# A first mixture of experts in plain fp32: weights and x on two DMA queues, transposed activations in two banks

**Profile.** One profiled execution on the slowest core, in us unless ns is written; L12 is line 12 of the kernel. 1 busy time (PEld: TensorE's weight loads), 2 busy tenths in 40 slices (PEclk: granted clock), 3 DMA queues, 4 the chain that ended last, 5 costly groups with the idle time before them and its releaser, 6 DMA issues.

```text
span 271.7 us, 5526 instructions; the slowest of 8 cores (256.0 to 271.7 us)
## 1 busy us (share of the span) xinstructions
PE 241.9 (89%) x1855; PEld 213.9 (79%) x1855; DVE 186.6 (69%) x483; ACT 146.0 (54%) x497; POOL 139.3 (51%) x279
## 2 busy tenths in 40 slices
PE   7867989998999889979799999997998696999992
PEld 7757878477988788868688888886797584999992
DVE  3695835719999899996733686789638946335574
ACT  2361024689889788985732467755537145333240
POOL 2093943810115888787387348898004502992150
PEclk9995999999999999997855899999669889999999
DMA  5949900301446430151339221131010106300001
GB/s 132 250 106 241 279 24 0 117 1 27 120 100 153 144 82 10 22 105 21 99 57 359 71 60 25 36 74 46 4 26 15 39 0 192 120 0 2 0 2 41
DMA packets 35372, 21.75 MB, mean 80 GB/s; under 512 B 16720, under 2 KB 34320, under 8 KB 35344
## 3 DMA queue, kind: packets, MB, share of 16 engines
q1 hardware_dynamic: 35344, 21.40, 29.6%
HBM read 20.07 MB, written 1.31 MB: 79 GB/s over the span
## 4 chain that ended last, share of the span: by engine, by line
PE 39%; ACT 7%; DVE 7%; issue 2%; DVEq 0%; ACTq 0%
PE bank L102 11%; PE bank L1355 4%; PE bank L659 3%; DVE u_eo L1207 3%; PE bank L1380 3%; PE bank L782 2%; PE bank L774 2%; PE bank L1365 2%; PE bank L1327 2%; PE bank L735 2%; ACT F L798 1%; ACT Y L807 1%; DVE x L435 1%; PE bank L1321 1%; PE bank L763 1%
## 5 line engine op out<-in xcount | busy, mean ns | idle before, releaser
L854 DVE SCALAR_TENSOR_TENSOR conv<-bank,conv_taps,conv 128x254 f32<-128x254 f32 (+2 forms) x128 | 54.9, 474 | 9.4 <-ACT conv L931 7.3
L1022 PE MATMUL bank<-hT,projections_or_mlp 128*128 128x256 f32 x192 | 45.4, 380 | 0.0
L1022 PEld LDWEIGHTS bank<-hT,projections_or_mlp 128*128 128x128 f32 x192 | 35.3, 190 | 4.4 <-issue 0.2
L1126 POOL TENSOR_TENSOR Yb<-Yb,outer 128x60 f32<-128x60 f32 (+24 forms) x104 | 32.1, 308 | 8.1
L1123 POOL TENSOR_TENSOR outer<-Lb,Yb 128x60 f32<-128x60 f32 (+24 forms) x82 | 23.5, 286 | 17.3 <-DVE Yb L1126 7.2
L659 PE MATMUL bank<-ident 128*128 128x128 f32 x166 | 25.4, 310 | 3.1 <-POOL ident L1651 2.0
L659 PEld LDWEIGHTS bank<-ident 128*128 128x128 f32 x166 | 23.2, 220 | 3.9 <-POOL ident L1651 2.0
L931 ACT ACTIVATE conv<-bank,conv_taps 128x256 f32<-128x256 f32 x48 | 20.5, 491 | 9.9 <-PE bank L1022 9.9
L545 POOL TENSOR_TENSOR hidden_lo<-hc,hidden_hi 128x512 fp32r<-128x512 f32 x8 | 10.3, 1288 | 18.7 <-ACT hidden_hi L481 18.6
L1686 POOL TENSOR_TENSOR conv<-conv,hc 128x512 f32<-128x512 f32 x6 | 7.6, 1271 | 21.4 <-DVE conv L854 21.4
L435 DVE SCALAR_TENSOR_TENSOR x<-bank,comb,x 128x256 f32<-128x256 f32 x32 | 13.3, 475 | 5.2 <-PE bank L102 5.1
(11 more groups left out here) (255 smaller groups left out, 715.7 us busy)
## 6 DMA issues: line engine op xcount, KB each, us to landing
experts_or_gates<-in_Wa_dram SPq DMA_DIRECT2D x16, 128.0 KB, 3.7
experts_or_gates<-in_Wb_dram SPq DMA_DIRECT2D x8, 256.0 KB, 4.8
projections_or_mlp<-in_wq_dram SPq DMA_DIRECT2D x8, 256.0 KB, 3.5
projections_or_mlp<-in_wk_dram SPq DMA_DIRECT2D x8, 256.0 KB, 4.2
projections_or_mlp<-in_wv_dram SPq DMA_DIRECT2D x8, 256.0 KB, 5.0
wo<-in_wo_dram SPq DMA_DIRECT2D x8, 256.0 KB, 3.0
Lb<-l_dram SPq DMA_DIRECT2D x12, 128.0 KB, 2.8
wgb<-in_wgb_dram SPq DMA_DIRECT2D x8, 128.0 KB, 4.3
```

Of the source, the lines that this page charges most:

```text
L854: last = nc.vector.scalar_tensor_tensor(out=out, in0=g.bank[c][:, at:at + T - s], scalar=g.taps[:, c * TAPS + TAPS - 1 - s, u * PER + hh:u ...
L1022: last = nc.tensor.matmul(g.bank[c][:, hh * T:(hh + 1) * T], g.wqkv[:, u % WSLOTS, c, k, hh * DH:(hh + 1) * DH], g.hT[:, k, :], start=(k = ...
L1126: ops.tensor_tensor(Y[:, 0:width, j + 1:], Y[:, 0:width, j + 1:], terms, ALU.subtract).then_inc(*own.next())
```

**Old kernel.**

| what | us |
|---|---|
| median of 3 runs (lowest to highest) | 272.67 (270.8 to 273.08) |
| profiled execution: span of its slowest core, core 3 | 271.7 |
| spans of all cores in it | 256.0 to 271.7 |
| TensorE / VectorE / ScalarE / GpSimd busy | 241.9 / 186.6 / 146.0 / 139.3 |
| mean granted TensorE clock, core 3 (all cores: 0.922 to 0.990) | 0.922 of full |

**Reference program.**

```python
def ffn(x):                       # mixture of experts, 8 experts, rank 128, top 2
    norm = maximum(norm(x), 1e-12)
    p = softmax(x / norm @ router_w)
    combine = top-2 of p, normalised to sum 1, zero elsewhere
    return sum over e of combine[:, e, None] * (x @ Wa[e] @ Wb[e])

x = x + 0.5 * ffn(layernorm(x))   # the first mixture of experts
x = x + attn(layernorm(x))        # gated delta-rule attention (16 heads), then a gated MLP
x = x + 0.5 * ffn(layernorm(x))   # the second mixture of experts
```

**Change tried.** The first mixture's products become plain fp32 products: no splits of weights, of the transposed activations or of the hidden values, and GpSimd has no part in it. Wa and the first half of x go on SyncE's queue, Wb, the router and the second half of x on ScalarE's. The transposed activations go to two PSUM banks, one evicted by ScalarE and one by VectorE. The normalised x is released by token tile; the outputs of "down" turn through three banks instead of two. The hidden values of the four pairs go to four buffers. The second mixture keeps its three passes.

```diff
+    g.first_hidden = [x[:] for x in (g.hc[0], g.hc[1], g.conv[0], g.conv[1])]
...
+def first_up_load(sp, g, S, d):
+    for e in range(0, NE, 2):
+        for k in range(KT):
+            sp.dma_start(g.wa[:, k, e:e + 2], d["Wa"][e:e + 2, k * P:(k + 1) * P, :].rearrange("e p r -> p e r")
+                         ).then_inc(S(f"experts_in{e}"), 16)
+
+
+def first_down_load(act, g, S, d):
+    for e in range(0, NE, 2):
+        act.dma_start(g.wb[:, e:e + 2], d["Wb"][e:e + 2].rearrange("e r d -> r e d")
+                      ).then_inc(S(f"first_down_in{e}"), 16)
...
-DOWN_BANKS = (2, 4)
+DOWN_BANKS = (3, 4)
+XT_BANKS = (0, 6)
...
-def ffn_vector(nc, dve, g, S, n, x, out):
-    def split(p, second):
-
-        w, parts = expert_parts(g, p, second)
-        if (p, second) in SCALAR_HIGHS:
-            dve.wait_ge(S("experts_hi"), SCALAR_HIGHS.index((p, second)) + 1)
-        else:
-            dve.wait_ge(S(f"experts_in{2 * p}"), 16 * (KT + 1))
-            nc.vector.tensor_copy(parts[0], w).then_inc(*g.v.next())
-            g.v.wait(dve)
-        nc.vector.tensor_tensor(parts[1], w, parts[0].bitcast(F32), ALU.subtract).then_inc(S("vector_split"), 1)
...
-    if n == 0:
-        split(0, 0)
-        split(0, 1)
...
-    if n == 0:
-        split(1, 0)
-        split(1, 1)
...
-    if n == 0:
-        split(3, 0)
...
+def first_vector(nc, dve, g, S):
+    norm_vector(nc, dve, g, S, 0, g.x)
+    dve.wait_ge(S("xT"), 2)
+    nc.vector.tensor_copy(g.xnT[:, 1, :], g.bank[XT_BANKS[1]][:, 0:T]).then_inc(S("xnT"), 1)
+    router_vector(nc, dve, g, S, 0)
     for e in range(NE):
...
+def first_scalar(nc, act, g, S):
     def hidden(p):
-
-        act.wait_ge(S("up"), n * PAIRS + p + 1)
-        wait(act, S("hc_lo"), n * PAIRS + p - 1)
+        act.wait_ge(S("up"), p + 1)
+        nc.scalar.activation(g.first_hidden[p], g.bank[2 + p % 2][:], ACT.Copy).then_inc(S("hc"), 1)
+
+    norm_scalar(nc, act, g, S, 0)
+    act.wait_ge(S("xT"), 1)
+    nc.scalar.activation(g.xnT[:, 0, :], g.bank[XT_BANKS[0]][:, 0:T], ACT.Copy).then_inc(S("xn_hi"), 1)
+    length_scalar(nc, act, g, S, 0)
+    hidden(0)
+    router_scalar(nc, act, g, S, 0)
...
+def first_tensor(nc, pe, g, S):
+    for k in range(KT):
+        for t in range(TT_):
+            pe.wait_ge(S("xn"), t + 1)
+            last = nc.tensor.transpose(g.bank[XT_BANKS[k]][:, t * P:(t + 1) * P], g.xn[:, t, k * P:(k + 1) * P],
+                                       g.ident[:])
+        last.then_inc(S("xT"), 1)
+    warm(nc, g, 2)
+
+    def up(p):
+        pe.wait_ge(S(f"experts_in{2 * p}"), 16 * KT)
+        wait(pe, S("hc"), p - 1)
+        for i in range(2):
+            for k in range(KT):
+                if p == i == 0:
+                    pe.wait_ge(S(("xn_hi", "xnT")[k]), 1)
+                last = nc.tensor.matmul(g.bank[2 + p % 2][:, i * T:(i + 1) * T], g.wa[:, k, 2 * p + i, :],
+                                        g.xnT[:, k, :], start=(k == 0), stop=(k == KT - 1))
+        last.then_inc(S("up"), 1)
+
+    def down(p):
+        pe.wait_ge(S(f"first_down_in{2 * p}"), 16)
+        pe.wait_ge(S("hc"), p + 1)
+        for i in range(2):
+            e = 2 * p + i
+            wait(pe, S("weighed"), max(e - DOWN_BANKS[0] + 1, 0) * TT_)
+            for t in range(TT_):
+                last = nc.tensor.matmul(down_bank(g, 0, e)[:, t * D:(t + 1) * D],
+                                        g.first_hidden[p][:, i * T + t * P:i * T + (t + 1) * P], g.wb[:, e, :],
+                                        start=True, stop=True)
+            last.then_inc(S("down"), 1)
+
+    up(0)
+    router_tensor(nc, pe, g, S)
+    up(1)
+    for p in range(PAIRS):
+        if p + 2 < PAIRS:
+            up(p + 2)
+        down(p)
+        if p == 1:
+            taps_tensor(nc, pe, g, S)
...
-    if n == 0:
-        split(2, 0)
-        split(2, 1)
-        for p in range(PAIRS - 1):
-            hidden_low(nc, pool, g, S, n, p)
-        split(3, 1)
-        hidden_low(nc, pool, g, S, n, PAIRS - 1)
...
-            sp.dma_start(g.x[:], d["x"].rearrange("(t p) d -> p t d", p=P)).then_inc(S("x_in"), 16)
-            sp.dma_start(g.router[:], d["router_w"].rearrange("(k p) e -> p k e", p=P)).then_inc(S("router_in"), 16)
-            ffn_load(sp, g, S, d)
+            sp.dma_start(g.x[:, 0, :], d["x"][0:P]).then_inc(S("x_in"), 16)
+            first_up_load(sp, g, S, d)
...
-            ffn_pool(nc, pool, g, S, 0)
...
         def _(dve):
-            dve.wait_ge(S("x_in"), 16)
             ffn_masks(nc, dve, g, S)
-            ffn_vector(nc, dve, g, S, 0, g.x, g.x1)
+            dve.wait_ge(S("x_in"), 16 * TT_)
+            first_vector(nc, dve, g, S)
...
+            act.dma_start(g.x[:, 1, :], d["x"][P:T]).then_inc(S("x_in"), 16)
+            act.dma_start(g.router[:], d["router_w"].rearrange("(k p) e -> p k e", p=P)).then_inc(S("router_in"), 16)
+            first_down_load(act, g, S, d)
             nc.scalar.preload_act_table_set(LOG_EXP)
-            ffn_scalar(nc, act, g, S, 0)
+            first_scalar(nc, act, g, S)
```

More of the change, by code:

```diff
@@ L316, in stats_vector @@
     last.then_inc(S(who + "_mv"), 1)
-VECTOR_SPLITS = [(0, 0), (0, 1), (1, 0), (1, 1), (3, 0)]
-POOL_SPLITS = [(2, 0), (2, 1), (3, 1)]
-SCALAR_HIGHS = [(0, 0), (0, 1)] + POOL_SPLITS
 def expert_parts(g, p, second):
@@ L329, in expert_parts, with norm_vector @@
     return g.wa[:, :, 2 * p:2 * p + 2], [x[:, :, 2 * p:2 * p + 2] for x in g.wa_parts]
[L332 to L336, removed]
-    else:
-        pe.wait_ge(S("experts_split"), len(POOL_SPLITS) + 2 * p + second + 1)
-DOWN_BANKS = (2, 4)
+DOWN_BANKS = (3, 4)
+XT_BANKS = (0, 6)
 def down_bank(g, n, e):
     return g.bank[4 + e % DOWN_BANKS[n]]
-def ffn_vector(nc, dve, g, S, n, x, out):
-    def split(p, second):
-        w, parts = expert_parts(g, p, second)
-        if (p, second) in SCALAR_HIGHS:
-            dve.wait_ge(S("experts_hi"), SCALAR_HIGHS.index((p, second)) + 1)
-        else:
-            dve.wait_ge(S(f"experts_in{2 * p}"), 16 * (KT + 1))
-            nc.vector.tensor_copy(parts[0], w).then_inc(*g.v.next())
-            g.v.wait(dve)
-        nc.vector.tensor_tensor(parts[1], w, parts[0].bitcast(F32), ALU.subtract).then_inc(S("vector_split"), 1)
+def norm_vector(nc, dve, g, S, n, x):
     stats_vector(nc, dve, g, S, n, x, "f", g.f_stats, g.f_mv)
@@ L363, in ffn_vector @@
     for t in range(TT_):
-        last = nc.vector.tensor_scalar(g.xn[:, t, :], x[:, t, :], g.f_mv[:, t, 0:1], g.rstd[:, t:t + 1], ALU.subtract,
-                                       ALU.mult)
-    last.then_inc(S("xn"), 1)
+        nc.vector.tensor_scalar(g.xn[:, t, :], x[:, t, :], g.f_mv[:, t, 0:1], g.rstd[:, t:t + 1], ALU.subtract,
+                                ALU.mult).then_inc(S("xn"), 1)
     nc.vector.tensor_tensor(g.q1[:], g.f_mv[:, :, 1], g.rstd[:], ALU.mult).then_inc(*g.v.next())
@@ L372, in ffn_vector, with router_vector @@
     nc.vector.tensor_scalar(g.q3[:], g.q2[:], float(D), 1e-24, ALU.mult, ALU.max).then_inc(S("q3"), 1)
-    if n == 0:
-        split(0, 0)
-        split(0, 1)
[L377 to L380, removed]
-    if n == 0:
-        split(1, 0)
-        split(1, 1)
+def router_vector(nc, dve, g, S, n):
     dve.wait_ge(S("router"), n + 1)
@@ L424, in ffn_vector, with weigh, second_vector @@
                                    ).then_inc(*g.v.next())
-    if n == 0:
-        split(3, 0)
     g.v.wait(dve)
-    for e in range(NE):
[L430 to L438, removed]
-            taps_vector(nc, dve, g, S)
+def weigh(nc, dve, g, S, n, e, x, out):
+    dve.wait_ge(S("down"), n * NE + e + 1)
+    for t in range(TT_):
+        if e > 0:
+            dve.wait_ge(S("weighed"), (n * NE + e - 1) * TT_ + t + 1)
+        nc.vector.scalar_tensor_tensor(
+            out=out[:, t, :], in0=down_bank(g, n, e)[:, t * D:(t + 1) * D], scalar=g.comb[:, t, e:e + 1],
+            in1=(x if e == 0 else out)[:, t, :], op0=ALU.mult, op1=ALU.add).then_inc(S("weighed"), 1)
+def first_vector(nc, dve, g, S):
[3 more added lines that the diff above has]
+    router_vector(nc, dve, g, S, 0)
+    for e in range(NE):
+        weigh(nc, dve, g, S, 0, e, g.x, g.x1)
+        if e == NE // 2:
+            taps_vector(nc, dve, g, S)
+def second_vector(nc, dve, g, S):
+    norm_vector(nc, dve, g, S, 1, g.x2)
+    dve.wait_ge(S("xn_hi"), 2)
+    nc.vector.tensor_tensor(g.xn_parts[1], g.bank[0][:].rearrange("p (k t) -> p k t", k=KT),
+                            g.xn_parts[0].bitcast(F32), ALU.subtract).then_inc(S("xn_lo"), 1)
+    nc.vector.tensor_copy(g.xnT[:], g.bank[0][:].rearrange("p (k t) -> p k t", k=KT)).then_inc(S("xnT"), 1)
+    router_vector(nc, dve, g, S, 1)
+    for e in range(NE):
+        weigh(nc, dve, g, S, 1, e, g.x2, g.x1)
 def taps_vector(nc, dve, g, S):
@@ L448, in taps_vector, with norm_scalar @@
     last.then_inc(S("taps_T"), 1)
[L451 to L456, removed]
+def norm_scalar(nc, act, g, S, n):
     act.wait_ge(S("f_mv"), n + 1)
@@ L461, in ffn_scalar, with length_scalar @@
```

(89 more changed lines are left out.)

**Forecast.** The first mixture, a serial head, was taken as bound by splits, then by VectorE without them. Its sum near 20.3 us, some 12.7 us sooner, less 1.5 us allowed back, gave 261.5 us, range 257.5 to 266.5.

**After the run.** Faster: a run takes 2.8% less time than it did.

The changed kernel took 265.15 us at the median (264.46 to 276.31, 4 runs) against 272.88 us before (270.8 to 273.16, 4 runs). The ratio is 0.9716, with a 95% interval of 0.9642 to 0.979: faster by 7.7 us.

What follows compares the result with a forecast made beforehand.

Steps and rivals of the forecast that it cites:

- a first mixture done 12.7 us sooner: First mixture, all splits removed: its sum done near 20.3 us instead of about 33, some 12.7 us sooner.
- 1.5 us allowed back: Allowance against the gain: 1.5 us for the clock or for ScalarE's start, since ScalarE issues DMAs first.
- A serial head: First mixture: the attention's layer norm needs its finished sum, so time taken out moves everything behind it forward.
- The bound in the new head: After the router's chain ends at 13.0, VectorE bounds: sixteen weighings at 0.41, 7.3 us with taps and gaps.
- The start of the products: First mixture: transposes as now, first product at 7.6 us, where it waited until 9.95 for split activations.
- The router's chain: About fifteen small steps after the logits at 9.7: 3.3 us without GpSimd's splits instead of 6.6, ending at 13.0.
- The loads: First mixture's loads on two queues should keep ahead of the products, with 6.1 us to landing.
- The way to a slower kernel: Sparser TensorE work leaves half clock through gates and front: 19.44 busy us double, about 279 us; slower by over 1%: 0.03.

**Why the prediction held, and which step of it failed.**

The forecast was 261.5 us (257.5 to 266.5), from a first mixture done 12.7 us sooner and 1.5 us allowed back; measured were 265.15 us, 7.7 less than before. The direction and its reason held. The gain was put too high: 11.2 us forecast, 7.7 measured. The first mixture's sum came 6.9 us sooner (33.05 to 26.16 in the profiled executions), so its term missed by 5.8 us. That the time still fell into the range is in part luck: the 1.5 us allowed for the clock and for ScalarE's start were not needed on the slowest core, and took up some of the miss, and the time fell by 0.8 us more than the sum moved.

**The main cause** of the 7.7 us is that the splits are gone, and with them TensorE's waits for split parts and the half clock that followed one of them. On the slowest cores the attention's projections began 7.4 us sooner: the first product started 1.1 us earlier (9.95 to 8.86), the half clock was 2.5 us, and TensorE's idle time less the dearer products 3.7 us. The kernel before with nothing but the plain fp32 products put in, every split and wait kept, took 0.9986 of its time (0.9913 to 1.006), and its attention began its projections at 40.0 us on the mean of the cores, against 39.7 before and 34.0 with the whole change. The changed kernel without any split but with three fp32r passes per product, over fixed tiles in place of the weights' values, began them at 32.1 us. So it is neither the count nor the kind of the products. The change's third output bank, its two banks for the transposed activations and the release by token tile were not put back one by one. For the first the trace before gives a size: TensorE waited 0.36 us for an output bank on its slowest core, where it waited 3.14 us for the low part of one weight. What the other two add to the 1.1 us of the earlier start is not shown.

**A serial head.** The prediction said that time taken out of the first mixture moves all behind it forward. It did: from the first projection product to the end the cores took 225.4 us on the mean before and 225.5 after.

**The bound in the new head: this step failed.** The prediction took four fp32 products to be about 1.0 us, and let sixteen weighings on VectorE bound the rest, with the sum done near 20.3. A plain fp32 product leaves two records of 0.22 us in the trace, so it takes 0.44, and four are 1.8 us. The 0.25 us forecast for one is about the time of one record, so one record was probably read as one product. The 32 products then are 14.1 us of the 15.9 between the first and the last, VectorE waits, and the sum was done at 26.2. Three fp32r passes take 0.36: the new products are dearer than what they replace. With three passes and no splits the last product was done 2.4 us sooner, and with one pass the attention began at 30.4 us on the mean in place of 34.0. The Trainium skill, "FP8 and Floating Point Precision", section TensorE Precision Notes, counts four passes for a true fp32 product; the trace agrees roughly, 0.44 against 0.12 for one fp32r pass, 3.7 times.

**The start of the products.** Forecast at 7.6, measured at 8.86. With its share of the splits gone GpSimd reaches its fills and selects for the later inverses at 2.7 us (27.5 before), and they ran beside the normalisation: two VectorE instructions took 2.19 us where they take 0.74. With the set-up held back until the first expert's output they took 0.74, the first product came at 7.75 and the projections at 31.4 us on that core. The prediction had counted GpSimd as free, and did not ask what it would do next. The Trainium skill, "SBUF — State Buffer", section Who interferes with whom, tells of a port pair shared by the two engines, which copies, casts and tensor-scalar operations can take and for which one engine blocks the other, and says that VectorE's other instructions stay out of it when at most one input lies in SBUF. The normalisation, a tensor-scalar operation, agrees (2.19 against 0.74), and so do the weighings, of whose two tiles one lies in PSUM: they took 1.66 us for four beside the same set-up, 1.66 without it.

**The router's chain.** Put at 3.3 us without GpSimd's splits, it took 2.56 (12.20 to 14.76), against 6.6 before. Right, and worth nothing here, since TensorE's first output came after it.

**The loads.** Allowed as sufficient on two queues, and they were, but for a wait of 0.2 us on one core. For the first mixture one queue would have done: with the loads back on one, the projections began at 33.4 and 33.9 us on the mean of the cores in two profiles, against 34.0. For what follows it stays open: with one queue the whole took 261.75 us in one measurement and 269.43 in another, on a second chip and at a lower clock, where the kernel before took 269.56 to 272.92.

**The clock.** The allowance of 1.5 us covered it for seven cores of eight. The way to a slower kernel, a half clock through gates and front, did not come: all cores of the profiled execution were at the full clock from 24 to 40 us, and seven began the projections at 33.0 to 34.0. The eighth, at the lower level before that, shows what it costs. TensorE on core 2 of the changed kernel:

```profile
7.95 0.33 PE L514 MATMUL bank<-ident,xn 128*128 128x128 f32 x1 [2.00 <-DVE xn L353]
9.29 0.90 PE L514 MATMUL bank<-ident,xn 128*128 128x128 f32 x3 [1.01 <-DVE xn L353]
...
10.84 3.62 PE L526 MATMUL bank<-xnT,experts_or_gates 128*128 128x256 f32 x8
...
38.29 1.89 PE L1057 MATMUL bank<-hT,projections_or_mlp 128*128 128x256 f32 x8
```

On this core the first half of x landed 0.7 us later than on core 6, the slowest at the end; TensorE waited 2.00 and 1.01 us for the slowed normalisation, started its products 2.0 us after core 6, and ran the first eight records in 3.62 us at the lower level. It began its projections 5.2 us after core 6, and of these some 3.3 us are the clock (19.1 us from the first product to the start of what follows the last, against 15.85).

**What to carry to other kernels.**

Count the products in the code against the records in the trace before pricing one: in this trace a plain fp32 product is two records and 0.44 us, dearer than three fp32r passes at 0.36, and it pays only because it needs no split. A change of precision that removes work on other engines is priced by the waits on that work, not by TensorE's passes. And when an engine is set free, look at what stands next in its program: here its set-up ran beside the one step that everything waited for.

**What was not expected of the hardware.**

- Equal waits, unequal clocks: before, two cores idled 3.13 and 3.14 us at the same place; one came back at the full clock and one at the lower level, 2.5 us apart in the length of the first mixture's products. Two others idled 2.90 us there and came back at the lower level too.
- Less work for TensorE did not pay in full: with one fp32r pass per product in place of three, and no splits, the granted clock between 8.85 and 19.9 us was 0.69 on one core, and the passes took 0.21 us in place of 0.12. Three other cores show a granted clock of 1.00 for the same stretch, with passes 0.21 us apart as well: the spacing of equal products is the surer sign.
- Within one execution of the changed kernel the cores' spans were 251.6 to 263.6 us with mean clocks of 0.996 to 0.938. That scatter is larger than the change, and only a mark inside the trace (here the start of the attention's projections), read on all cores, could tell kernels 1 or 2 us apart.
